# A Mamba-2 layer with a LoRA-MoE gate: the mix copy goes first, and the output products are split into three fp32r terms

### Which function is being tuned?

```python
x = xn = layernorm(x)                                # and x itself is kept for the last line
proj = xn @ in_proj_w.T                              # gate 8192 | hs, B, C 8192+2048 | dt 128
hBC  = silu(causal_conv4(hBC) + conv_b)
y    = ssm_scan(hs, B, C, dt, A) + D * hs            # 128 heads of 64
xg   = y * silu(gate)
xr   = xg * rsqrt(mean(xg * xg over 1024) + eps)     # 8 groups
s    = (xr * norm_weight) @ out_proj_w.T             # 8192 -> 512
g    = silu(xn @ W_base.T + b_base + lora(xn, router top 2 of 8))
out  = x + s * g
```

### Which lines change?

1. In step 1, ScalarE's copy `hmix_t` stands in front of the rounding of a gate item, and not behind it.
2. The output products of p = 0 to 13 are computed in three fp32r terms. Their weights are rounded like those of the gate: both kinds go through five half-item buffers (`NSETS`), three parts ahead of their use (`LEAD`). y is split as well, by ScalarE (high, with the norm's weight) and VectorE (low).
3. y is turned at the end of a step and split at the start of the next one. The gate's silu stands in front of the part's rounding.
4. A step's items are loaded in the order gate, out, hs instead of hs, gate, out. A ring buffer with an out item is given back when its low half is made. Several tiles share space, and several semaphores are merged.

```diff
+SPLIT_OUT = NQ - 2
+NSETS = 5
+LEAD = 3
...
+    return hs + gate if q < 2 else gate + out + hs
...
+def set_at(x):
+    q, jj = divmod(x, QT)
+    if jj % 2 == 0:
+        n = gate_at(q)
+        return ("gate", n, jj // 2) if n is not None and GATE_JOBS.index(n) >= PLAIN_JOBS else None
+    return ("out", q - 2, jj // 2) if 0 <= q - 2 < SPLIT_OUT else None
...
+        def high_part(act, x):
+            if set_at(x) in SET_NO:
+                kind, n, half = set_at(x)
+                i = SET_NO[set_at(x)]
+                wait_item(act, s, (kind, n))
+                if i >= NSETS:
+                    half_used(act, i - NSETS)
                 ks = slice(half * KD // 2, (half + 1) * KD // 2)
+                act.activation(w_hi[i % NSETS][:], ring_of(s, (kind, n))[:, ks, :], ACT.Copy).then_inc(w_hi_done, 1)
+        def low_part(pool, x):
+            if set_at(x) in SET_NO:
+                kind, n, half = set_at(x)
+                i = SET_NO[set_at(x)]
+                pool.wait_ge(w_hi_done, i + 1)
+                pool.tensor_tensor(w_lo[i % NSETS][:], ring_of(s, (kind, n))[:, ks, :], w_hi[i % NSETS][:].bitcast(F32),
+                                   ALU.subtract).then_inc(w_lo_done, 1)
...
         def gpsimd(pool):
             for q in range(STEPS + 1):
                 p = q - 1
-                for half in range(2):
-                    low_half(pool, q + AHEAD + 1, half)
+                for jj in range(QT):
+                    low_part(pool, q * QT + jj + LEAD)
+                    if live(p) and p < NQ - 1 and jj == (2 if is_wide(p) else 0):
+                        gate_y(p)
...
+            def high_y(p):
+                if 0 <= p < SPLIT_OUT:
+                    act.wait_ge(y_turned, p + 1)
+                    for jj in range(QT):
+                        act.activation(yt_hi[:, p % 2, jj, :], TURNED[:, jj * P:(jj + 1) * P], ACT.Copy,
+                                       scale=nw_t[:, p, jj:jj + 1]).then_inc(yt_hi_done, 1)
...
-                    if jj < 2:
-                        high_half(act, q + AHEAD + 1, jj)
                     if q == 1 and jj == 0:
-                        act.wait_ge(mix_turned, 1)
-                        act.activation(s.hmix_t[:], OWN[:, 0:P], ACT.Copy).then_inc(mix_copied, 1)
+                        act.wait_ge(router_psum, MIX_TURNED)
+                        act.activation(s.hmix_t[:], OWN[:, 0:P], ACT.Copy).then_inc(router_act, 1)
+                    if jj == 0:
+                        high_y(q - 2)
+                    if jj == QT - 1:
+                        gate_silu(gate_at(q))
+                    high_part(act, q * QT + jj + LEAD)
...
-                gate_silu(gate_at(q))
...
+                if p < SPLIT_OUT:
+                    dve.wait_ge(yt_hi_done, (p + 1) * QT)
+                    for jj in range(QT):
+                        low = dve.scalar_tensor_tensor(out=yt_lo[:, p % 2, jj, :], in0=TURNED[:, jj * P:(jj + 1) * P],
+                                                       scalar=nw_t[:, p, jj:jj + 1], in1=yt_hi[:, p % 2, jj, :].bitcast(F32),
+                                                       op0=ALU.mult, op1=ALU.subtract)
+                    low.then_inc(yt_done, 1)
+                    return
...
-                mm = pe.matmul(SUMS[g % 2][:], yt[:, p % 2, jj, :], ring_of(s, item)[:, jj, :], start=(p % 2 == 0 and jj == 0),
-                               stop=(p % 2 == 1 and jj == QT - 1))
+                hi, lo = w_hi[i % NSETS][:, jj % 2, :], w_lo[i % NSETS][:, jj % 2, :]
+                pe.matmul(SUMS[g % 2][:], yt_hi[:, p % 2, jj, :], hi, start=(p % 2 == 0 and jj == 0), stop=False)
+                pe.matmul(SUMS[g % 2][:], yt_hi[:, p % 2, jj, :], lo, start=False, stop=False)
+                mm = pe.matmul(SUMS[g % 2][:], yt_lo[:, p % 2, jj, :], hi, start=False, stop=(p % 2 == 1 and jj == QT - 1))
...
-                        if jj == 2 and not is_wide(p):
+                        if jj == 2 and p >= SPLIT_OUT:
                             turn_y(p)
...
-                if live(p) and is_wide(p):
+                if 0 <= p < SPLIT_OUT:
                     turn_y(p)
```

More of the change, by code:

```diff
@@ L239, in items_of_step @@
 def items_of_step(q):
-    return ([("hs", q)] if live(q) else []) + ([("gate", gate_at(q))] if gate_at(q) is not None else []) + \
-        ([("out", q - 2)] if live(q - 2) else [])
+    hs = [("hs", q)] if live(q) else []
+    gate = [("gate", gate_at(q))] if gate_at(q) is not None else []
+    out = [("out", q - 2)] if live(q - 2) else []
+    return hs + gate if q < 2 else gate + out + hs
 BASE = NQ
@@ L259, with is_split @@
 SIDE_JOBS = 6
+def set_at(x):
[4 more added lines that the diff above has]
+    return ("out", q - 2, jj // 2) if 0 <= q - 2 < SPLIT_OUT else None
+SETS = [set_at(x) for x in range(STEPS * QT) if set_at(x) is not None]
+SET_NO = {item: i for i, item in enumerate(SETS)}
+def is_split(kind, n):
+    return (kind, n, 0) in SET_NO
 def ring_of(s, item):
@@ L284, in main_part @@
         x_hi, x_lo = sb("x_hi", [P, KD, CH], F32R), sb("x_lo", [P, KD, CH], F32R)
-        g_hi = [sb(f"g_hi{i}", [P, KD, QW], F32R) for i in range(2)]
-        g_lo = [sb(f"g_lo{i}", [P, KD, QW], F32R) for i in range(2)]
+        w_hi = [sb(f"w_hi{i}", [P, KD // 2, QW], F32R) for i in range(NSETS)]
+        w_lo = [sb(f"w_lo{i}", [P, KD // 2, QW], F32R) for i in range(NSETS)]
         xs = sb("xs", [P, 2, D], F32)
@@ L319, in main_part @@
         exp_r = sb("exp_r", [ROWS, 2, 2, BLOCK, CH], BF16)
+        assert QW <= KD * RA and QW <= KD * H
         wra_s = sb("wra_s", [P, KD, RA], F32)
@@ L331, in main_part @@
         nw_t = sb("nw_t", [P, NQ, QT], F32)
-        x_prev = sb("x_prev", [P, QW], F32)
+        x_prev = wra_s[:].rearrange("p k r -> p (k r)")[:, 0:QW]
+        y_off = wdt_s[:].rearrange("p k r -> p (k r)")[:, 0:QW]
         x_own = sb("x_own", [P, QW], F32)
-        y_off = sb("y_off", [P, QW], F32)
         mix = sb("mix", [P, 2, QH, CH], F32)
+        g_diag = mix[:, 0]
         sgate = sb("sgate", [P, NSG, QW], F32)
@@ L340, in main_part @@
         rms = sb("rms", [P, NQ // 2], F32)
-        yt = sb("yt", [P, 2, QT, CH], F32)
+        yt_hi = sb("yt_hi", [P, 2, QT, CH], F32R)
+        yt_lo = sb("yt_lo", [P, 2, QT, CH], F32R)
+        yt = mix[:, 1].rearrange("c (i j) t -> c i j t", i=2)
         res = sb("res", [P, D], F32)
-        share = sb("share", [P, 2, D], F32)
+        share = xs
         bias_row = sb("bias_row", [P, D], F32)
@@ L352, in main_part @@
             sem(f"{n}_in") for n in ("wdt", "small", "taps", "tables", "wra", "late"))
-        ident_made, consts_made, masks_made, pick_made = (sem(f"{n}_made") for n in ("ident", "consts", "masks", "pick"))
+        consts_made, masks_made, pick_made = (sem(f"{n}_made") for n in ("consts", "masks", "pick"))
         rstd_done, root_done, before_done, xn_done = (sem(n) for n in ("rstd_done", "root_done", "before_done", "xn_done"))
@@ L356, in main_part @@
         v, act_step = sem("setup_vector_step"), sem("setup_act_step")
-        ra_psum, ra_copied, route_step, route_exp = (sem(n) for n in ("ra_psum", "ra_copied", "route_step", "route_exp"))
-        mixed, mix_turned, mix_copied = sem("mixed"), sem("mix_turned"), sem("mix_copied")
+        router_psum, router_act, route_step, mixed = (sem(n) for n in ("router_psum", "router_act", "route_step", "mixed"))
         tab_turned, tab_copied = sem("tab_turned"), sem("tab_copied")
@@ L366, in main_part @@
         gate_psum, gate_taken, ffn_done = sem("gate_psum"), sem("gate_taken"), sem("ffn_done")
-        x_hi_done, x_lo_done, g_hi_done, g_lo_done = (sem(n) for n in ("x_hi_done", "x_lo_done", "g_hi_done", "g_lo_done"))
+        x_hi_done, x_lo_done, yt_hi_done = sem("x_hi_done"), sem("x_lo_done"), sem("yt_hi_done")
+        w_hi_done, w_lo_done, first_halves = sem("w_hi_done"), sem("w_lo_done"), sem("first_halves_used")
         prev_turned, own_turned = sem("prev_turned"), sem("own_turned")
@@ L377, in main_part @@
         SLOTS = ((slice(0, OWN0), slice(0, OWN0)), (slice(0, P), slice(OWN0, WIN)))
+        IDENT_MADE, RESET_MADE, ONES_MADE, ZEROS_MADE = 2, 3, 6, 8
+        LOGITS, MIX_TURNED = 1, 2
+        LOGITS_COPIED, EXP_MADE, MIX_COPIED = 1, 2, 3
         WARM = 30
@@ L406, in gate_no, with half_used @@
             return GATE_JOBS.index(n) + 1
[L408 to L414, removed]
-                ks = slice(half * KD // 2, (half + 1) * KD // 2)
-                act.activation(g_hi[j % 2][:, ks, :], ring_of(s, item)[:, ks, :], ACT.Copy).then_inc(g_hi_done, 1)
-        def low_half(pool, j, half):
-            if PLAIN_JOBS <= j < len(GATE_JOBS):
+        def half_used(engine, i):
+            kind, n, half = SETS[i]
+            if half == 0:
+                engine.wait_ge(first_halves, len([m for m in SETS[:i + 1] if m[2] == 0]))
+            elif kind == "gate":
+                engine.wait_ge(gate_psum, gate_no(n))
+            else:
+                engine.wait_ge(out_psum, n + 1)
```

(63 more changed lines are left out.)

39 lines of the change are left out of this document (19 added, 20 removed).

### Where does the old version spend its time?

How to read it: one execution, slowest core, us unless ns; L and a number is a source line. 1 busy time by engine, 2 the same in 40 slices (tenths; PEclk the granted TensorE clock), 3 DMA queues, 4 the chain that set the end, 5 groups by cost and what they waited for, 6 DMA issues and landing times.

```text
span 245.2 us, 3734 instructions; the slowest of 8 cores (241.2 to 245.2 us)
## 1 busy us (share of the span) xinstructions
PE 224.2 (91%) x1258; PEld 173.5 (71%) x1258; DVE 158.5 (65%) x417; ACT 122.2 (50%) x210; POOL 106.5 (43%) x104
## 2 busy tenths in 40 slices
PE   7799999941999999999989899999999999998991
PEld 7688696630977777778778577777777777776770
DVE  3399788960284938775684665657393848668752
ACT  2674776331327777464361545548355555435420
POOL 6605208700636263650450992847384476040120
PEclk9999999998599999999999999999999999999998
DMA  5999999999629597959393686988979799790001
GB/s 124 310 316 330 318 314 302 311 274 373 235 51 301 155 297 249 305 184 286 131 294 162 231 281 208 310 275 257 299 286 303 277 306 303 263 338 11 4 4 51
DMA packets 10263, 59.02 MB, mean 241 GB/s; under 512 B 1862, under 2 KB 2398, under 8 KB 3454
## 3 DMA queue, kind: packets, MB, share of 16 engines
q1 hardware_dynamic: 9614, 57.95, 73.3%
q0 software_dynamic: 624, 0.77, 1.0%
HBM read 57.73 MB, written 0.66 MB: 238 GB/s over the span
## 4 chain that ended last, share of the span: by engine, by line
PE 48%; DMA 22%; issue 14%; DVE 5%; POOL 5%; ACT 3%; SPq 1%; ACTq 0%; DVEq 0%; POOLq 0%
PE bank L1060 20%; DMA ring<-in_w_gate 19%; PE bank L1122 9%; PE bank L1072 4%; DMA ring<-in_w_bc 3%; POOL g_lo L423 3%; PE bank L1112 3%; DVE acc L704 3%; PE bank L1079 2%; PE bank L1081 2%; PE bank L1080 2%; PE bank L1141 2%; PE bank L1151 2%; POOL y L560 2%; PE bank L1200 1%
## 5 line engine op out<-in xcount | busy, mean ns | idle before, releaser
L704 DVE SCALAR_TENSOR_TENSOR acc<-bank,taps,acc 128x128 f32<-128x128 f32 (+2 forms) x240 | 85.9, 358 | 55.0 <-ACT acc L578 48.0
L1060 PEld LDWEIGHTS bank<-xt,ring 128*128 128x128 f32 x640 | 84.0, 192 | 17.0 <-issue 13.7
L1060 PE MATMUL bank<-xt,ring 128*128 128x132 f32 (+2 forms) x640 | 88.9, 286 | 2.5 <-DVE acc L704 1.6
L578 ACT ACTIVATE acc<-bank,taps 128x128 f32<-128x128 f32 (+2 forms) x80 | 36.5, 459 | 57.0 <-PE bank L1060 56.6
L423 POOL TENSOR_TENSOR g_lo<-ring,g_hi 128x1024 fp32r<-128x1024 f32 x24 | 56.4, 2371 | 8.8 <-ACT g_hi L416 8.8
L560 POOL TENSOR_TENSOR y<-y,sgate 128x512 f32<-128x512 f32 x15 | 19.0, 1267 | 88.7 <-DVE y L904 66.8
L1122 PE MATMUL bank<-ring,yt 128*128 128x512 f32 x112 | 52.6, 592 | 0.0
L416 ACT ACTIVATE g_hi<-ring 128x1024 fp32r<-128x1024 f32 x24 | 25.2, 1051 | 28.8 <-DMA ring<-in_w_gate 28.8
L1122 PEld LDWEIGHTS bank<-ring,yt 128*128 128x128 f32 x112 | 19.5, 190 | 13.6 <-issue 13.4
L1079 PE MATMUL bank<-g_hi,x_hi 128*128 128x512 f32 x48 | 21.1, 440 | 1.7 <-issue 1.6
L1072 PE MATMUL bank<-ring,xt 128*128 128x512 f32 x40 | 18.5, 598 | 2.2 <-DMA ring<-in_w_base 1.8
(11 more groups left out here) (183 smaller groups left out, 229.9 us busy)
## 6 DMA issues: line engine op xcount, KB each, us to landing
ring<-in_w_gate SPq DMA_DIRECT2D x16, 1024.0 KB, 7.1
ring<-in_w_hs SPq DMA_DIRECT2D x16, 1024.0 KB, 12.0
ring<-in_w SPq DMA_DIRECT2D x16, 1024.0 KB, 10.2
ring<-in_w_bc SPq DMA_DIRECT2D x4, 1024.0 KB, 16.4
ring<-in_w_base SPq DMA_DIRECT2D x1, 1024.0 KB, 26.0
wra_s<-in_w_ra SPq DMA_DIRECT2D x1, 272.0 KB, 15.4
xs<-in_x_win SPq DMA_DIRECT2D x1, 256.0 KB, 3.2
wdt_s<-in_w_dt SPq DMA_DIRECT2D x1, 256.0 KB, 4.8
```

Of the source, the lines that this page charges most:

```text
L578: act.activation(acc_slot(s, t), tile_bank(s, t)[:, HALO:HALO + reach(t) + CH], ACT.Identity, bias=s.taps[:, t, KC:NTAP], scale=s.taps[:, ...
L704: dve.scalar_tensor_tensor(out=a, in0=tile_bank(s, t)[:, older:older + reach(t) + CH], scalar=s.taps[:, t, k:k + 1], in1=a, op0=ALU.mult, ...
L1060: mm = pe.matmul(tile_bank(s, t)[:, 0:width], w[:, k, jj * P:(jj + 1) * P], s.xt[:, k, WIN - width:WIN], start=(k == 0), stop=(k == KD - 1))
```

### How fast was the old version?

| what | value |
|---|---|
| time, median of 3 | 246.84 us |
| the profiled execution: time / span of the slowest core (6) | 246.97 / 245.2 us |
| busy PE / PEld / DVE / ACT / POOL | 224.2 / 173.5 / 158.5 / 122.2 / 106.5 us |
| spans of the eight cores | 241.2 to 245.2 us |
| stretch 157 to 169 us, busy of 12 us: PE / DVE / ACT / POOL | 11.94 / 7.72 / 6.25 / 7.76 us |
| DMA in that stretch | 300 GB/s, busy share 0.88 |
| DMA in slices 2 to 8 of 40 (6 to 49 us) | 302 to 330 GB/s |
| one step, as PE starts its first tile: step 10 / step 11 | 159.48 / 170.49 us |
| first part of step 2 / of step 14 on PE | 71.82 / 214.06 us |
| POOL adds to `res`, x7 | 1.27 us each |
| ACT, per `first_tap` from a 128x128 PSUM tile | 0.46 us |

### What happened to the run time?

The kernel now needs 5.5% more time.

The changed kernel takes 261.2 us (median of 4 runs, 259.01 to 267.29) against 246.88 us for the kernel before in the same comparison: 1.055 times as long, 95% interval 1.048 to 1.063. The forecast was 238 us. In some executions of each kernel the cores of one or both dies run at a lower granted clock and take longer; medians are over all executions of a kernel, ratios over those without this, and where no execution was free of it, single cores at the higher clock are compared. The changed kernel's profiled execution took 260.99 us, with a span of 259.2 us on core 6.

What follows compares the result with a forecast made beforehand. The prediction took TensorE to bound the kernel from step 2 on, after one hole ahead of it. Its sum was 246.8 - 5 (hole) - 9 (products) + 6 (waits), about 238 us, 8 times in 10 between 231 and 245 us.

Steps and rivals of the forecast that it cites:

- The hole in step 1 goes, -5 us.: Ahead of step 2, TensorE's 5.5 us idle for the hmix_t copy goes; next transfers then bound the stretch: -5 us.
- Three terms save TensorE 0.6 us a step, of 11.0 us.: Output products: six fp32r products replace two plain ones, saving TensorE 0.3 us a half, 0.6 us a step.
- The 9 us over 14 steps: Output products: TensorE's saving of 0.6 us a step, taken over 14 steps, about -9 us.
- GpSimd has 11.4 us of work a step against TensorE's 10.4 us.: Normal steps: four low halves, y and half an add give GpSimd 11.4 us, where TensorE would want 10.4 us.
- GpSimd's lead of three parts and the two wide steps [...] cover most of it: Step 2 to end of 13: GpSimd's excess is mostly absorbed, its 135 us being about what TensorE needs.
- I give back 6 us for such waits.: Allowance of +6 us for waits, with GpSimd and TensorE lacking slack, ScalarE loaded more and the ring filling fast.
- ScalarE's load of 9.5 us a step: Two more roundings and four copies of y give ScalarE some 9.5 us of work a step, with waits in between.
- The strongest way to slower, 250 us.: GpSimd inherits ScalarE's waits; ten normal steps become 12.2 us, losing 12 us; ends near 250 us; chance of slower 0.09.

### Why was the prediction wrong?

The main cause of the slowdown: the three-term output products put more work in front of TensorE, on ScalarE, VectorE and GpSimd, than fits into the step that TensorE shortened. Two ways lead to the output product, y's split over ScalarE and VectorE and the low halves on GpSimd, both ended later than TensorE wanted them, and one was hidden behind the other. With the ScalarE orders undone (y turned in the third part of its own step outside the wide heads, and the exponentials of steps 1 to 3 ahead of the gate's silu) the changed kernel fell from 261.2 to 252.6 us; with most of GpSimd's low halves of the output weights left out on top of that it fell to 240.7 us, where the kernel before took 246.2 us in that comparison. Leaving out the GpSimd work alone gave nothing (261.35 us), and turning y early alone took at most 2.7 us (258.5 and 260.1 us). The six normal steps from 8 to 14 show it best: 69.3 us in the change, 69.2 us with GpSimd alone relieved, 68.2 us with y alone turned early, 61.1 us with both (the exponentials, first in that kernel too, changed nothing there by themselves: 69.2 us). It was 64.4 us before.

Point by point:

- *The hole in step 1 goes, -5 us.* Right in kind. The kernel before with only the copy moved took 243.4 us against 247.0 us, a gain of 3.6 us by the medians (4.8 us by the ratio of 0.981). In the full change, where the gate item is also loaded one place earlier, TensorE turned the tile of step 2 at 64.5 instead of 74.1 us, a gain of 9.6 us. The term was too small; among what it left out is the granted clock behind the hole, 0.50 from 61 to 65 us before and 1.00 once the copy was moved.
- *Three terms save TensorE 0.6 us a step, of 11.0 us.* The saving is right for the normal steps: three whole steps show 10.28 us of TensorE each after, 10.98 us before. The 11.0 us were read from one step; the six from 8 to 14 average 10.73 us before, and 10.18 us with both ways relieved. The 9 us over 14 steps were never seen: with both ways relieved, step 8 to 14 is 3.3 us shorter than before, and the stretches from 2 to 5, 5 to 8 and 14 to 16 are still 0.4, 2.2 and 0.7 us longer.
- *GpSimd has 11.4 us of work a step against TensorE's 10.4 us.* Right to the tenth: 11.4 us busy against 10.3 us. A step that failed is the next one: "GpSimd's lead of three parts and the two wide steps [...] cover most of it". The lead is given by ScalarE, which works through one list in TensorE's rhythm. GpSimd stood 37 us waiting for high halves, 27 us of it ahead of step 8, and time that it stands early is not there to cover later steps. With y turned early and the exponentials first, a step from 8 to 14 still took 11.4 us, GpSimd's own 11.4 us.
- *"I give back 6 us for such waits."* This is the term that was mis-sized, and it was not worked out from anything. Behind the start the forecast has 3 us less than before (9 us saved, 6 us given back); measured were 23.6 us more, waits and the halved clock behind them. So in place of the 6 us stand over 30 us, if the products save what was forecast. ScalarE's load of 9.5 us a step was judged by its sum (9.1 us measured), and that sum does fit. What did not fit is the order. From the turning to its low half, y's way over ScalarE and VectorE lasts 5.8 us in an odd normal step and 5.3 us in an even one, and TensorE has 4.2 us of other work for that time. In an odd step a square root and its table load (1.5 us together) stand in that way; with them moved behind the split, the wide steps took 41.1 us, as before the change, in place of 44.0 us. And the gate's silu in front of the exponentials made three table loads out of one at the ends of steps 2 and 3. The forecast took neither from the diff.
- *The halved clock.* Not in the forecast. A stall of 3.44 us at the end of step 2 was followed by 9 us at a granted clock of 0.50, with products 0.43 us apart instead of 0.23 us. From step 2 to 5 the change lost 11.0 us, of which reordering the exponentials alone gave 6.9 us back.
- *The strongest way to slower, 250 us.* It says that ScalarE's waits are handed to GpSimd, which never catches up. That is one of the two ways that came, and the hidden one: with GpSimd alone relieved the time stayed at 261.35 us. The split of y, which held TensorE in the changed kernel, is not in it. It was priced at 12.2 us for each of ten normal steps. The six steps from 8 to 14 took 11.5 us each, and the rest was lost in steps 2 to 5, where table order and clock were not in its price, in the wide steps, and in steps 14 and 15 (+3.6 us).

The kernel of 240.7 us, which leaves out part of GpSimd's work, also shows how little was to be had. With the copy moved alone the kernel before reaches 0.981 of its time, and the whole change with both ways relieved 0.978, with intervals that overlap (0.974 to 0.987, 0.974 to 0.981).

### What carries over to other kernels?

When one engine's work is cut by moving some to helpers, add up each helper's list for the shortened step, then trace the longest chain through their in-order lists from its release to its use, and hold it against what the main engine has to do in between. Two chains of nearly equal length hide each other: taking down one of them shows nothing, so before a suspect is cleared it has to be relieved together with the next one. Where ScalarE alternates between functions, putting one of them further ahead can add a table load at each change (three in place of one here), and a long stall of TensorE can be paid again in clock, as the one of 3.44 us was.

### What did the runs show of the hardware?

- `rms<-ymv`, a VectorE operation on one column with both inputs in SBUF, waited for GpSimd. It took 0.22 us where GpSimd was idle (77.64 us in the change, GpSimd's row having ended at 76.94), and 1.38 us where it started during a GpSimd operation, ending with that one (167.38 against 167.34 us). The Trainium skill, "SBUF — State Buffer", section "SBUF: two separate sides", has an exclusive lock on a port pair that VectorE with two SBUF inputs and GpSimd share, held for a whole instruction. The ends of the rows agree with that.
- The wait can be longer than the rest of one GpSimd operation. With the root behind the split of y, the same operation started at 175.51, was passed over at about 177.4 and 179.8 us, and ended only with GpSimd's fourth operation in a row (5.5 us on each of the cores 2, 3, 6 and 7). Operations in a row are not enough for this: in the change, at 167.34 us, it got in between two of them that followed each other without a gap. What decides is not shown.
- The releaser that the profile names for a wait can be wrong: with most of GpSimd's low halves of the output weights left out, the 1.13 us "for w_lo" stayed 1.13 us.
- A low half of 128x1024 fp32 took GpSimd 2.39 us in the change. By the Trainium skill, "GPSIMD Engine Reference", section "Elementwise — side-by-side cycle accounting", an addition of 2048 fp32 elements a partition takes 4497 ns; half of that, 2.25 us, is an estimate for 1024, and the trace is 6% above it.
